# A recommendation tower on one core: gathering two tables instead of one in the last pair of tiles

## The diff under test

The eighth lookup too is skipped in the loop's last round, on TensorE, ScalarE and VectorE, and each tile of the last pair gathers, turns and moves two small tables instead of one. `EXTRA` is `[7, 8]` and `NP` is 9, so `LATES` holds 7 and 8, both of 10 chunks.

```diff
-        LATE = NP - 1
+        LATE = NP - 2
+        LATES = range(LATE, NP)
...
-                gone = (1, "look", LATE)
-                history = [(y, pair - 1, BANK[y]) for y in PASSAGE if not (is_pair(pair, FINAL) and y == gone)]
+                gone = [(1, "look", k) for k in LATES]
+                history = [(y, pair - 1, BANK[y]) for y in PASSAGE if not (is_pair(pair, FINAL) and y in gone)]
...
-                        if (pair + 1, k) != (FINAL, LATE):
+                        if pair + 1 < FINAL or k < LATE:
                             load_picks(pair + 1, k)
...
-                for n, k in enumerate([LATE] if is_pair(pair, FINAL) else EXTRA):
+                for n, k in enumerate(LATES if is_pair(pair, FINAL) else EXTRA):
                     f = PICKED[k]
                     pool.indirect_dma_start(
...
-                nc.scalar.copy(emb[q][:, :, NR + LATE], late_banks[q][:, 0, :]).then_inc(extra_moved, 1)
+                nc.scalar.copy(emb[q][:, :, NR + LATE:NR + NP],
+                               late_banks[q][:, 0:len(LATES), :].rearrange("d s b -> d b s")).then_inc(extra_moved, 1)
...
-                    elif looks and g == LATE and not isinstance(pair, int):
+                    elif looks and g >= LATE and not isinstance(pair, int):
 
                         with act.If(pair < FINAL - 1):
                             move_look(pair + 1, g, False)
...
                     with dve.If(pair < FINAL - 1):
-                        mark(pair + 1, LATE, False)
+                        for k in LATES:
+                            mark(pair + 1, k, False)
...
-                pe.wait_ge(extra_gathered[q], 16 * len(EXTRA) + 16)
-                nc.tensor.transpose(late_banks[q][:, 0, :], extra[:, q, 0, :], ident[:, :]).then_inc(extra_turned, 1)
+                pe.wait_ge(extra_gathered[q], 16 * len(EXTRA) + 16 * len(LATES))
+                for n in range(len(LATES)):
+                    last = nc.tensor.transpose(late_banks[q][:, n, :], extra[:, q, n, :], ident[:, :])
+                last.then_inc(extra_turned, 1)
...
-                    if looks and x == (1, "look", LATE) and not isinstance(pair, int):
+                    if looks and kind == "look" and g >= LATE and not isinstance(pair, int):
 
                         with pe.If(pair < FINAL - 1):
                             pe.wait_ge(*previous(pair, x, looks))
```

## The program it belongs to

```python
e = jnp.stack([tbl_0[ids[:, 0]], ..., tbl_25[ids[:, 25]]], axis=1)   # 2048 x 26 x 128
sd = jnp.einsum('bfd,bd->bf', e, dense)
ss = jnp.einsum('bfd,bgd->bfg', e, e)
z = jnp.concatenate([dense, sd, ss[:, iu, ju]], axis=1)              # iu, ju: pairs f < g
h = jnp.concatenate([z, dense], axis=1)                              # 2048 x 607
h = jnp.maximum(h @ W_top1 + b_top1, 0.0)                            # 512
h = jnp.maximum(h @ W_top2 + b_top2, 0.0)                            # 256
y = h @ W_top3                                                       # 1
```

## The kernel as it stood

| | |
|---|---|
| median of 3 runs | 374.34 us (374.05 to 375.02) |
| profiled execution: its time, its span | 374.32 us, 372.5 us |
| TensorE busy (share of the span) | 344.0 us (92%) |
| GpSimd busy | 263.4 us (71%) |
| VectorE busy | 230.0 us (62%) |
| ScalarE busy | 153.4 us (41%) |
| chain that ended last, by engine | PE 82%, DVE 11%, issue 5% |
| granted clock | 1.0 |

### Its profile

How to read it: one execution, slowest core, us unless ns; L and a number is a source line. 1 busy time by engine, 2 the same in 40 slices (tenths; PEclk the granted TensorE clock), 3 DMA queues, 4 the chain that set the end, 5 groups by cost and what they waited for, 6 DMA issues and landing times.

```text
span 372.5 us, 14819 instructions
## 1 busy us (share of the span) xinstructions
PE 344.0 (92%) x6458; PEld 320.6 (86%) x6458; DVE 230.0 (62%) x133; ACT 153.4 (41%) x393; POOL 263.4 (71%) x286
## 2 busy tenths in 40 slices
PE   1877997999999999999999999999999999999977
PEld 1766897889998899989998999988999889988865
DVE  5696999287925699077870969437891668502330
ACT  1688272236324443155422454224532444323723
POOL 6777777777777777777777777777777777777400
DMA  6993479232322223223222223322222212212100
GB/s 172 263 221 85 126 196 245 59 77 71 77 68 65 71 69 79 64 58 82 68 73 58 67 74 71 77 56 74 67 77 57 60 52 58 55 49 60 38 5 0
DMA packets 23718, 31.17 MB, mean 84 GB/s; under 512 B 6722, under 2 KB 17746, under 8 KB 23692
## 3 DMA queue, kind: packets, MB, share of 16 engines
q0 software_dynamic: 8896, 18.24, 19.4%
q1 hardware_dynamic: 14764, 12.55, 13.2%
q10 hardware_dynamic: 32, 0.01, 0.0%
HBM read 30.77 MB, written 0.01 MB: 83 GB/s over the span
## 4 chain that ended last, share of the span: by engine, by line
PE 82%; DVE 11%; issue 5%; DMA 1%; ACT 1%; SPq 0%; DVEq 0%
PE psT L673 33%; PE psG L735 13%; PE psM L767 12%; PE psT L697 8%; PE psM L780 8%; DVE hot L570 7%; PE psM L758 3%; PE psM L788 2%; DVE low L585 2%; PE psM L748 1%; DMA ids_here<-picks 1%; PE psT L767 0%; DVE gram L596 0%; ACT high L385 0%; ACT psM L384 0%
## 5 line engine op out<-in xcount | busy, mean ns | idle before, releaser
L348 POOL DMA_INDIRECT rows<-tbl,idx x272 | 256.9, 944 | 83.5 <-issue 80.8
L570 DVE TENSOR_TENSOR hot<-ids_here,psR 125x2048 fp32r<-125x2048 int16 (+1 forms) x69 | 166.7, 2445 | 14.5 <-PE psT L673 10.0
L596 DVE STREAM_TRANSPOSE gram<-psG 128x864 f32<-128x864 f32 (+1 forms) x32 | 43.3, 1438 | 113.0 <-PE psG L735 112.9
L673 PE MATMUL psT<-hot,high 125*128 125x256 f32 x586 | 85.5, 289 | 7.8 <-DVE low L585 5.9
L673 PEld LDWEIGHTS psT<-hot,high 125*128 125x128 f32 x586 | 74.4, 189 | 11.2 <-issue 5.0
L673 PE MATMUL psT<-hot,low 125*128 125x256 f32 x586 | 81.4, 282 | 0.0
L673 PEld LDWEIGHTS psT<-hot,low 125*128 125x128 f32 x586 | 74.8, 188 | 0.0
L418 ACT COPY emb<-psT 128x128 f32<-128x128 f32 x69 | 28.1, 407 | 96.2 <-PE psT L673 90.0
L735 PE MATMUL psG<-emb 128*27 128x27 f32 x4096 | 55.1, 193 | 6.8 <-issue 2.0
L735 PEld LDWEIGHTS psG<-emb 128*27 128x27 f32 x4096 | 45.1, 104 | 16.9 <-issue 11.2
L428 ACT COPY emb<-psT 128x512 f32<-128x512 f32 (+1 forms) x80 | 43.5, 556 | 18.2 <-PE psT L697 18.2
(11 more groups left out here) (41 smaller groups left out, 129.0 us busy)
## 6 DMA issues: line engine op xcount, KB each, us to landing
ids_here<-picks SPq DMA_DIRECT2D x69, 64.0 KB
rows<-tbl,idx POOLq DMA_INDIRECT x272, 2.6
raw<-tbl SPq DMA_DIRECT2D x6, 448.0 KB
raw<-tbl SPq DMA_DIRECT2D x3, 560.0 KB
rows<-dense SPq DMA_DIRECT2D x16, 64.0 KB
w1p<-w_pairs SPq DMA_DIRECT2D x1, 702.0 KB
gram<-w_dense SPq DMA_DIRECT2D x1, 512.0 KB, 7.4
w2s<-w SPq DMA_DIRECT2D x1, 512.0 KB, 5.7
```

The source lines that it names most:

```text
L348: pool.indirect_dma_start(out=rows[q][:, s, :], out_offset=None, in_=tables[f], in_offset=bass.IndirectOffsetOnAxis(ap=idx[:, tile, f:f + ...
L570: nc.vector.tensor_tensor(hot[k % HOTS][:, 0:ch, :], ids_here[k][0:KR, :].unsqueeze(1).broadcast_to([KR, ch, 2 * P]), psR[0:KR, row_at[ch] ...
L596: nc.vector.transpose(dst, src).then_inc(gram_turned, 1)
L673: last = nc.tensor.matmul(bank[:, 0:2, :], part, one, start=(m == 0), stop=(m == len(parts) - 1))
```

## Timing with the edit

The kernel needs nearly the same time, 0.44% more.

The changed kernel takes 1.0044 times the time of the kernel before (95% interval 1.0024 to 1.0063): 374.34 x 0.0044 = 1.6 us more, about 376.0 us where 374.6 was predicted. Measured again beside runs of the kernel before, the ratio was 1.0069 (1.0044 to 1.0094). Both estimates are above 0.3% (the first interval reaches down to 0.24%), and 376.0 us lies outside of the range that was predicted.

A forecast was written before the change was run, and what follows sets the result against it. TensorE sets the pace in the rounds, but GpSimd's gathers, 1.25 us apart, hold the last tile's fourth turn: -2.2 us saved + 2.5 us wait = +0.3 us, so 374.6 us, between 373.6 and 375.7.

The forecast's parts named there:

- forecast of no change: Whole kernel: 374.6 us, +0.3 us; chance 0.67 for within 0.3%, 0.13 for faster, 0.20 for slower.
- the lookup's 2.4 us on TensorE: Loop's last round: one more skipped lookup takes 2.41 us off TensorE, 2.2 us net of two added transposes.
- the landing: Last tile's slot 15 gather: issued at 348.63 us, rows landed so that the fourth turn starts at about 350.8 us.
- the strongest way to a slower kernel: Gathers: completion reaches TensorE about 1 us after the last bytes, giving 375.6 us; chance of slower 0.20.
- what follows the fourth turn is unchanged: Last tile, behind the fourth turn: no change in time; the small cost of new branches is hidden in the wait.

## Afterwards

### Why the forecast of no change was wrong

**The main cause.** The change adds two gathers on GpSimd, which issues them one behind the other, 1.25 us apart. Both stand ahead of the rows that TensorE needs for the fourth turn of the last tile (the transposes of the rows in slots 12 to 15). So these rows land later than TensorE comes for them, and TensorE waits: 2.09 and 3.86 us in two traces of the changed kernel, where the trace of the kernel before has no wait. Added alone to the kernel before, the two gathers make it 1.0053 times as long (1.0029 to 1.0076), about 2.0 us; the whole change, 1.0044 (1.0024 to 1.0063), and 1.0069 (1.0044 to 1.0094) when measured again. So with the gathers in place the skipped lookup makes no measurable difference. With the lookup skipped and no extra gathers in the last pair, the kernel takes 0.9911 of the time before (0.9879 to 0.9942). In two of the traces, one with the whole change and one with the gathers alone, the wait is followed by a stretch at half the clock, which took 1.79 and 1.55 us more than the same work before. That this makes the loss larger is read from the sums of the traces; the runs in which the wait was filled didn't show it in the time.

**Right: the lookup's 2.4 us on TensorE are swallowed at that turn.** In the second trace of the changed kernel the last round runs 36 lookup matmuls in 4.32 us, where the kernel before runs 56 in 6.72 us: 2.40 us less, as forecast. The forecast had the gather for slot 15, the last that this turn needs, take over the time that the last gather of all had, and TensorE wait 2.5 us for it. In the first trace of the changed kernel TensorE waited 2.09 us there, in the second 3.86 us, and the chain of waits ran through GpSimd's gathers instead of TensorE's matmuls.

**Too small: the landing.** The forecast read 2.2 us from issue to landing off the end of the traffic, and had the turn start at 350.8 us, 0.3 us later than before. The chains give 2.48 and 2.57 us from issue to landing and another 0.14 us to the turn; with gathers that were issued 0.1 and 0.6 us later as well, the turn started at 351.44 and 351.85 us, 0.9 and 1.3 us later than in the trace of before. The end of the bytes was the wrong place to look. The page of the kernel before has a median from issue to landing for its 272 gathers, in its last column:

```profile
rows<-tbl,idx POOLq DMA_INDIRECT x272, 2.6
```

With 2.6 us and the 0.14 us to the turn, a gather issued at 348.63 us gives 351.4 us. The forecast had named such a late completion as the strongest way to a slower kernel, at about 1 us; what the chains show beyond its 2.2 us is 0.4 to 0.5 us. The page "DMA: Bandwidth & Descriptors" of the Trainium skill (section "Anatomy of one DMA — SWDGE (gpsimd) path") gives about 2.0 us and the bytes at 436 GB/s for a transfer issued from GpSimd; an estimate by it for 64 KB is 2.15 us, and the traces here, with 2.5 us, lie above it.

**The step that failed: "what follows the fourth turn is unchanged".** The forecast put everything behind this turn at no change. Two things there changed. First the clock: in the second trace of the changed kernel, whose execution was close to the median, TensorE's granted clock was 0.50 (1.2 of 2.4 GHz) in the windows from 350 to 354 us and 0.56 in the next, behind the wait, and the stretch from the turn to the last tile's products (the dot products among its rows) took 6.62 us instead of 4.83. With the gathers alone added the same stretch took 6.38 us. When the wait was filled with 24 transposes, the clock stayed at 1.00 and the stretch took 4.73 us. The page "TensorE: Matmul & The Clock Gate" of the Trainium skill (section "Part 1: The HAM clock gate (the "warmup" mystery)") says that the clock of TensorE's array is gated to 1.2 GHz when it has been idle and given back to work that goes on; the traces agree, with 0.50 behind waits of 2.26, 2.65 and 3.86 us and 1.00 where the wait was filled; behind the wait of 2.09 us in the first trace it stayed at 1.00. Second, in the other direction, a gap inside the products for which the trace names no releaser fell from 1.26 us to 0.28 and 0.14 us. In the second trace the sum is 1.33 (turn, 0.3 in the forecast) + 1.79 (clock) - 1.12 (gap) + 0.04 (a second gap, in the second layer) = 2.04 us, and its span is 2.0 us longer than that of before.

The mean granted clock of each execution points the same way: it was 1.000 in 29 of 51 executions of the kernel before, in none of 27 of the changed kernel, and in none of 11 with the gathers alone. The mean doesn't tell where in an execution the clock fell.

**Not the cause: the branches and the moved code.** The kernel with the lookup skipped by the same branches, but with the gathers of before, takes 0.9963 of the time before (0.9941 to 0.9984). That they cost something smaller is not excluded.

**What misled.** The forecast stood on a single trace, and so did the first look at the result, whose span of 372.5 us was equal to that of before. There the clock was lower early on (0.68 between 30 and 40 us), TensorE came to the turn at 349.35 us, waited only 2.09 us, and no lower clock followed. In the second trace it came at 348.0 us. A saving on TensorE that meets a stream at a fixed pace makes the wait longer, and here the longer wait came with a stretch at the lower clock behind it.

**What stays open.** Whether filling the wait gains time: with 24 transposes the clock held, but the gaps behind them were 2.19 us in one place instead of 0.14 and 1.38 us in two, the gathers came 0.6 us later in that trace, and the ratio stayed at 1.0067. Whether the kernel before also waits at that turn at times can't be told from its one trace; its mean clock was below 1.000 in 22 of 51 executions, so a lower clock is no mark of the change alone. The cause of the gaps in the last products, and why they are shorter in the changed kernel, was not tried.

### What to carry to other kernels

When work moves from a busy engine to one that issues at a fixed pace, look up the last consumer of that stream: its slack has to hold both the saving of the one and the added issues of the other (here 2.2 and 2.5 us). If it doesn't, the price may not be the wait alone: here waits of TensorE of 2.26 and 3.86 us were followed by a stretch at half the clock, which took another 1.55 and 1.79 us. To tell when a gather lands, read the time from issue to landing (2.6 us on the page of before) and not the end of its bytes (2.2 us). And a median that one trace doesn't show asks for a second trace before the cause is named.

### What the runs showed of the hardware

- TensorE's clock went to 0.50 behind waits of 2.26 us (the gathers alone), 2.65 us (the skipped lookup alone) and 3.86 us (the changed kernel, second trace); behind one of 2.09 us (first trace) it stayed at 1.00. The length of a pause alone does not sort these cases: behind a gap of 2.19 us in the products the clock fell with six wide multiplications ahead (the 16 matmuls of the second layer took 3.62 us in the timeline, where the tile before has 1.95 us) and stayed at 1.00 with 24 transposes ahead, and behind one of 1.93 us it fell with the skipped lookup alone.
- In the straight code at the end, the places of the gaps without a releaser follow the code: they lie 128 matmuls apart, and with 24 transposes ahead the second one came 24 matmuls earlier, 238 instead of 262 matmuls behind the start of the products. Their lengths do not follow from the code alone: inside the products 1.26 and 1.53 us in the two traces with the code of before, 0.28 and 0.14 us in those of the changed kernel, and 0.70 us with the skipped lookup alone, whose code on TensorE is the changed kernel's.
- A multiplication of f32 with 512 columns appears as two in the trace, and six of them took 5.35 us, where 24 transposes of 128 columns took 2.77 us.
